# Wide attentions as one pipelined stage, and a packed last MLP chunk, in a two-layer decoder

**Profile.** How to read it: one execution, slowest core, us unless ns; L and a number is a source line. 1 busy time by engine, 2 the same in 40 slices (tenths; PEclk the granted TensorE clock), 3 DMA queues, 4 the chain that set the end, 5 groups by cost and what they waited for, 6 DMA issues and landing times. The chain is left out here.

```text
span 4712.5 us, 87906 instructions
## 1 busy us (share of the span) xinstructions
PE 4406.3 (94%) x31376; PEld 2762.0 (59%) x31376; DVE 2949.1 (63%) x10294; ACT 2639.7 (56%) x6827; POOL 1190.7 (25%) x757
## 2 busy tenths in 40 slices
PE   4778999898999899999999999999999999999995
PEld 2445666565666555666666666666666666666663
DVE  1341222377777687777777777777777777777762
ACT  1221222366666567666666666666666666666660
POOL 0000000000000054333333333333333333333320
PEclk9998999999999999999999999999999999999997
DMA  4000000100000100010101110111001100110001
GB/s 153 7 20 0 0 0 0 52 2 4 17 22 8 42 21 19 20 46 24 37 19 47 28 35 17 47 28 37 17 21 44 39 21 20 46 34 27 19 15 38
DMA packets 78629, 128.54 MB, mean 27 GB/s; under 512 B 13858, under 2 KB 48404, under 8 KB 77844
## 3 DMA queue, kind: packets, MB, share of 16 engines
q1 hardware_dynamic: 78228, 123.28, 9.0%
HBM read 68.74 MB, written 4.19 MB: 15 GB/s over the span
## 5 line engine op out<-in xcount | busy, mean ns | idle before, releaser
L454 PE MATMUL psum<-f_wqkv,f_xsT 128*128 128x512 f32 x2304 | 1075.1, 595 | 4.1 <-ACT f_raw L591 2.7
L806 POOL TENSOR_TENSOR f_raw<-f_rot 128x512 f32<-128x512 f32 x384 | 487.4, 1269 | 1776.2 <-DVE f_rot L666 1776.2
L605 ACT ACTIVATE f_prob<-f_prob,f_nb,f_rq 128x128 f32<-128x128 f32 x1536 | 740.2, 488 | 9.3 <-DVE f_nb L715 8.4
L707 DVE CUSTOM_DVE_ANT_0 f_prob<-psum,f_band 128x128 f32<-128x128 f32 x1536 | 355.8, 286 | 524.2 <-issue 410.1
L454 PEld LDWEIGHTS psum<-f_wqkv,f_xsT 128*128 128x128 f32 x2304 | 400.4, 191 | 322.1 <-issue 317.5
L553 PE MATMUL psum<-f_xnT,f_w 128*128 128x512 f32 (+1 forms) x1152 | 526.8, 597 | 1.9 <-ACT f_xnT L626 1.1
L811 POOL TENSOR_TENSOR f_rn<-f_ss,f_half_pow 128x32 f32<-128x32 f32 x96 | 522.2, 5439 | 11.2
L589 ACT ACTIVATE f_sq<-psum 128x512 f32<-128x512 f32 x384 | 229.4, 597 | 254.5 <-PE psum L454 254.4
L730 DVE TENSOR_SCALAR f_prob<-f_prob,f_rs 128x128 f32<-128x128 f32 x1536 | 351.6, 292 | 13.7 <-DVE f_rs L724 0.2
L553 PEld LDWEIGHTS psum<-f_xnT,f_w 128*128 128x128 f32 (+1 forms) x1152 | 198.2, 179 | 276.2 <-issue 273.6
L571 ACT COPY f_pT<-psum 128x512 f32<-128x512 f32 x192 | 111.5, 581 | 434.3 <-PE psum L434 434.3
(11 more groups left out here) (226 smaller groups left out, 7879.9 us busy)
## 6 DMA issues: line engine op xcount, KB each, us to landing
f_v_near<-f_v SPq DMA_DIRECT2D x168, 256.0 KB, 3.7
f_wqkv<-in_Wqkv SPq DMA_DIRECT2D x36, 512.0 KB, 5.8
w_moe_W<-in_L_ffn_W SPq DMA_DIRECT2D x2, 4096.0 KB
f_w<-in_W SPq DMA_DIRECT2D x6, 1364.0 KB, 5.6
f_wo<-in_Wo SPq DMA_DIRECT2D x6, 1024.0 KB, 6.6
f_xs<-x_all SPq DMA_DIRECT2D x24, 254.0 KB
h_mask_int<-in_mask_BxSxS_ik SPq DMA_DIRECT2D x16, 256.0 KB, 2.6
f_w<-in_W SPq DMA_DIRECT2D x6, 640.0 KB
```

Of the source, the lines that this page charges most:

```text
L454: mm = nc.tensor.matmul(ps.ap(step), xsT[:, c, t * P:(t + 1) * P], wqkv[:, c, i * HALF:(i + 1) * HALF], start=c == 0, stop=c == KC - 1)
L605: ex = nc.scalar.activation(pr, pr, ACT.Exp, bias=nb[:, t % 2, h:h + 1], scale=rq8[:, t, h:h + 1], accum_out=sums[:, t % 2, h:h + 1])
L707: red = nc.vector.tensor_tensor_reduce(prob[:, (4 * n + 2 * j + i) % 16, :], ps.ap(key)[:, j * P:(j + 1) * P], band[:, min(t, 1), :], 1.0, ...
L806: nc.gpsimd.tensor_tensor(raw[:, (4 * t + i) % 8, :], rot[:, n % 2, 0, :], rot[:, n % 2, 1, :], ALU.add).then_inc(rope_done, 1)
```

**Timings so far.**

- median of 3 runs: 4715.07 us
- the profiled execution's own time: 4714.29 us
- its span: 4712.5 us
- TensorE busy: 4406.3 us (94%)
- VectorE busy: 2949.1 us (63%)
- ScalarE busy: 2639.7 us (56%)
- GpSimd busy: 1190.7 us (25%)
- granted clock, mean: 0.984

**Reference program.**

```python
# layer 0, self attention (one head of 256, rotary tables folded in)
q = hidden @ Wq.T + bq; k = hidden @ Wk.T + bk; v = hidden @ Wv.T + bv
q = q * t + rotate_every_two(q) * t; k = k * t + rotate_every_two(k) * t
out = softmax(q @ k.T / sqrt(128)) @ v            # residual and layer norm follow
# layer 0, cross attention: q from x, k and v from ctx_1024, padding and causal mask
# layer 1, in each of 6 blocks: windowed attention of 16 heads of 64, then
hg = xn @ W1 + b1                                  # W1: (256, 2 * 682)
a, gate = split(hg, 2)
x = x + a * gelu(gate, approximate=False) @ W2 + b2   # W2: (682, 256)
```

**Patch.** The two wide stages become one stage, `stage_wide`, of eight bodies without a loop (four of self attention, four of cross attention). Each body's list of steps holds the attention of body j and, between its pieces, the transposes and projections of body j + 1 and the norm of body j - 1. qT, kT, v and the softmax's small tiles are doubled. The residual is added in place in x_all, and the copies xin, xb and y are gone. The first block loads ident and the first batch of x only; the other loads are issued by the wide stage. In the MLP stage the last chunks of both halves of W1 (42 columns each) share one stationary block of 128 columns, a at columns 0 to 41 and the gate at 64 to 105, so that one product `f1p` takes the place of `f1g 5` and `f1a 5`; the multiplication of that chunk on VectorE is the step `f1b`, at the front of step 15. GpSimd's copy of x ahead of the transposes is dropped; TensorE reads x_all.

```diff
+        def body():
+            early = {0: [("xt", 1, 0), ("xt", 1, 1)], 1: [("q", 1, 1)], 2: [("k", 1, 1)], 3: [("v", 1, 1)]}
+            late = {0: [("q", 1, 0)], 1: [("k", 1, 0)], 2: [("v", 1, 0)], 3: []}
+            for n in range(TB):
+                off = -1 if n == 0 else 0
+                yield from [("s", 0, n), ("max", 0, n), ("pt", off, n - 1), ("e", 0, n), *early[n],
+                            ("pv", off, n - 1), *late[n]]
+                if n == 1:
+                    yield from [("ln", -1), ("bias", 1)]
+                if n == 2:
+                    yield ("norm", -1)
+                if n == 3:
+                    yield ("mask", 1)
...
-                    sp.dma_start(x_all[:], ins["x"].rearrange("b (t p) d -> p (b t) d", p=P)
-                                 ).then_inc(landed["x"], 16)
-                    for st, dst, src in sorted(loads, key=lambda load: ORDER.index(load[0])):
-                        sp.dma_start(dst, src).then_inc(landed[st], 16)
-                    sp.wait_ge(landed["x"], 32)
+                    sp.dma_start(x_all[:, 0:S // P, :], x_tiles[:, 0:S // P, :]).then_inc(landed["x"], 16)
...
-            stage_wide_attention(nc, shared, "a0", a0, rope, cross=False)
-            stage_wide_attention(nc, shared, "x0", x0, None, cross=True)
+            stage_wide(nc, shared, a0, x0, rope, load_later)
...
+            def load_later(sp, load_source):
+                for st in ORDER:
+                    for of, dst, src in loads:
+                        if of == st:
+                            sp.dma_start(dst, src).then_inc(landed[st], 16)
+                    if st == "a0":
+                        sp.dma_start(x_all[:, S // P:, :], x_tiles[:, S // P:, :]).then_inc(landed["x_rest"], 16)
+                    elif st == "x0":
+                        load_source(0)
...
+                if n == N - 1:
+                    yield ("f1b", -1)
                 yield ("s", 0, n)
...
-                    4: [("xin", 1), ("tab", 1, 0)], 5: [("f2", -2, 2)], 6: [("f2", -2, 3)],
+                    4: [("tab", 1, 0)], 5: [("f2", -2, 2)], 6: [("f2", -2, 3)],
...
-                    14: [("f1g", -1, 4), ("f1g", -1, 5)],
-                    15: [("f1a", -1, 4), ("f1a", -1, 5), ("wo", 0, 2)]}.get(n, ())
+                    14: [("f1g", -1, 4), ("f1p", -1)],
+                    15: [("f1a", -1, 4), ("wo", 0, 2)]}.get(n, ())
...
+                    elif kind == "f1p":
+                        pe.wait_ge(ps.sem_drained(step), ps.before(step, it))
+                        for c in range(KC):
+                            mm = nc.tensor.matmul(ps.ap(step), w1[:, c, (HC - 1) * P:HC * P], xnT[:, c, :],
                                                   start=c == 0, stop=c == KC - 1)
                         mm.then_inc(ps.sem_filled(step), 1)
...
+                    elif kind == "f1b":
+                        key = ("f1p", off)
+                        dve.wait_ge(gate_ready, it + off + 1)
+                        nc.vector.scalar_tensor_tensor(
+                            out=hT[0:HREM, HC - 1, :], in0=ps.ap(key)[0:HREM], scalar=b1a[0:HREM, HC - 1:HC],
+                            in1=hT[0:HREM, HC - 1, :], op0=ALU.add, op1=ALU.mult).then_inc(ps.sem_drained(key), 1)
```

More of the change, by code:

```diff
@@ L103, in __init__ @@
         self.b1g = sb("b1g", [P, HC])
+        self.b1g_last = sb("b1g_last", [P, HC])
         self.qks = sb("qks", [P, 4, DH])
@@ L245, in stage_l1_ffn @@
         xn_ready = sem("xn_ready")
+        gate_ready = sem("gate_ready")
+        gaps_cleared = sem("gaps_cleared")
         x_ready = sem("x_ready")
@@ L410, in one_body @@
                     copy_near(ps, it, 1, 1)
-                if b == 0 and has(("f1a", -1, HC - 1)) and has(("s", 0, 0)):
-                    wait_drained(sp, ps, ("f1a", -1, HC - 1), it)
+                if b == 0 and has(("f1p", -1)) and has(("s", 0, 0)):
+                    wait_drained(sp, ps, ("f1p", -1), it)
+                    wait_drained(sp, ps, ("f1a", -1, HC - 2), it)
                     weights.load_w1(sp, l)
-                    announce(w1_weights, 80, l)
+                    announce(w1_weights, 128, l)
+            sp.wait_ge(gaps_cleared, 1)
             weights.load_w1(sp, 0)
@@ L442, in _ @@
                         c = step[2]
-                        pe.wait_ge(xin_ready, it + off + 1)
-                        transposes(step, it, [(t, xin[:, t, c * P:(c + 1) * P]) for t in range(TB)])
+                        pe.wait_ge(x_ready, it + off + 1)
+                        transposes(step, it, [(t, x_all[:, tile(it + off, t), c * P:(c + 1) * P]) for t in range(TB)])
                     elif kind == "qkv":
@@ L920, in stage_wide_attention @@
         rs_ready = sem("rs_ready")
[L921 to L932, removed]
+        biased = sem("biased")
@@ L933, in stage_wide_attention @@
+        full = list(body())
+        banks, ring = {}, 0
+        for step in full:
             kind = step[0]
-            if kind in banks:
-                for i in range(2):
-                    ps.fill(step + (i,), banks[kind][i])
+            if kind in ("xt", "pt"):
+                banks[step] = 2 + ring % 2
+                ring += 1
             elif kind == "s":
-                ps.fill(step, 4 + step[1] % 2)
-            elif kind == "pt":
-                ps.fill(step, 0 + step[1] % 2)
+                banks[step] = 4 + step[2] % 2
@@ L941, in stage_wide_attention, with cross, present @@
             elif kind == "pv":
-                ps.fill(step, 6 + step[1] % 2)
-        ps.finish(shared, NB)
+                banks[step] = 6 + step[2] % 2
+            elif kind in ("q", "k", "v"):
+                banks[step] = step[2]
+        def cross(j):
+            return j >= NB
+        def present(step, it):
+            j = it + step[1]
+            return 0 <= j < BODIES and (cross(j) or step[0] != "mask")
+        phases, ps = [], None
+        for it in range(-1, BODIES + 1):
+            ps = Psum(shared, it, ps, True)
+            steps = [step for step in full if present(step, it)]
+            for key, bank in banks.items():
+                if present(key, it):
+                    ps.fill(key, bank)
+            ps.finish(shared, 1)
+            phases.append((steps, ps, it))
@@ new lines, in wait_filled_two_ago, with wait_probs @@
+        def wait_filled_two_ago(eng, ps, kind, n, it):
+            if n >= 1:
+                key = (kind, -1 if n == 1 else 0, n - 2)
+                if key in ps.bank:
+                    wait_filled(eng, ps, key, it)
+            else:
+                wait_filled_in_last_body(eng, ps, (kind, 0, TB - 2), it)
+        def wait_probs(eng, ps, it, n):
+            if cross(it - (n < 0)):
+                eng.wait_ge(exp_ready, (it - NB) * TB + n + 1)
+            elif n < 0:
+                wait_drained_in_last_body(eng, ps, ("s", 0, TB - 1), it)
+            else:
+                wait_drained(eng, ps, ("s", 0, n), it)
@@ L949, in _, with load_source @@
         def _(sp):
[L950 to L957, removed]
+            def load_source(b):
+                sp.dma_start(srcT[:], w_cross["ctxT"][b].rearrange("(c p) s -> p c s", p=P)).then_inc(src_ready, 16)
+                sp.dma_start(mask_int[:], w_cross["mask"][b].partition_broadcast(P)).then_inc(mask_landed, 16)
+            load_later(sp, load_source)
+            for b in range(1, NB):
+                _, ps, it = phases[NB + b - 1]
+                wait_filled(sp, ps, ("v", 1, 1), it)
+                sp.wait_ge(keep_ready, b)
+                load_source(b)
         @block.tensor
@@ L962, in empty @@
                 pe.wait_ge(ps.sem_drained(key), ps.before(key, it))
[L964 to L970, removed]
+            for steps, ps, it in phases:
                 for step in steps:
-                    kind = step[0]
+                    kind, off = step[:2]
+                    j = it + off
+                    w, src = (w_cross, srcT) if cross(j) else (w_self, xT)
@@ new lines, in _ @@
+                        c = step[2]
+                        if c == 0:
+                            if cross(j):
+                                pe.wait_ge(x_ready, j - NB + 1)
+                            elif j == 0:
+                                pe.wait_ge(shared["x_first"], 32)
+                            elif j == 1:
+                                pe.wait_ge(shared["x_rest"], 16)
+                        empty(step, it)
+                        for t in range(TB):
+                            mm = nc.tensor.transpose(ps.ap(step)[:, t * P:(t + 1) * P],
+                                                     x_all[:, tile(j, t), c * P:(c + 1) * P], ident[:])
@@ new lines, in _ @@
+                        mm.then_inc(ps.sem_filled(step), 1)
+                    elif kind in ("q", "k"):
+                        e = step[2]
+                        if kind == "q" and e == 0:
+                            if j == 0:
```

(116 more changed lines are left out.)

358 lines of the change are left out of this document (141 added, 217 removed).

**Effect.** Run time went down by 3.6%.

The changed kernel takes 4545.82 us (median of 4 runs, 4543.69 to 4549.41). The kernel before took 4715.69 us in the same comparison. The ratio is 0.964, with a 95% interval of 0.9623 to 0.9657, so 170 us are gone. The profiled execution has a span of 4541.9 us against 4712.5. Two slow runs are left out of all medians here: one of 11350.98 us of the kernel with all loads in the first block, and one of 21431.81 us of the kernel before.

A forecast was written before the change was run, and what follows sets the result against it. TensorE was taken to set the pace, partly idle in the wide attentions and full in the MLP stage. Gains of 35 + 84 + 41 = 160 us, less 5 for clock dips, gave 4560 us, range 4540 to 4588.

The forecast's parts named there:

- Start: Before the first projection: with only ident and a quarter of x ahead of the barrier, it starts near 17 us, 35 gained.
- Wide attentions: Self and cross attention: seven bodies at 28.7 us, with first projections and last body 248 us instead of 332, 84 gained.
- The cause named for it: Wide attentions: the next body's projections between scores and transposed probabilities cover the softmax chain, leaving 1.5 us of waits a body.
- MLP stage: MLP bodies: the packed product removes four 512-column instructions of 0.43 us each, 1.7 us a body, 41 us over 24.
- No stall from the new multiplication: MLP step 15: the multiplication at its head waits on a gate ready about when the scores are; no new stall expected.
- The strongest way to end slower: Late code fetch on every engine, and the late multiplication delaying scores and bank reuse in 24 MLP bodies: near 4730 us.
- GpSimd's copy of x: Leaving out GpSimd's copies was held to be worth nothing, since nobody waited for them.
- 5 us taken off for clock dips: Whole kernel: 5 us subtracted from the summed gain of 160 us for clock dips.
- Late code fetch in straight-line code: Every engine: straight-line code fetched late, which with the late multiplication would eat all three gains, ending near 4730 us.

**Why the prediction was right, and where it was not.**

The main cause of the measured gain is that TensorE no longer waits for the softmax chain in the wide attentions. The stretch from their first projection to the expert stage fell from 332.0 to 244.2 us, 87.8 of the 170 us, and with ScalarE's order and the place of the projections both put back as before it took 335.4 us, still without the loop over the batches. The MLP stage gives 43.0 us, 48.3 from the packed product less about 5 at the stage's head, and the start 35.6 us, most of it from the loads that are issued later. The last 4.1 us lie in stages that the change doesn't touch. The changed kernel with only the last MLP chunk put back as two products took the old time there (1245.6 us), so they are no effect that can be put down to the change. They go with the clock: TensorE's granted clock was 0.50 for 44.1 us of these stages before and for 33.2 us after.

- **Start: 35 us forecast, 35.6 measured.** The reading held: the first barrier waited for SyncE, which was busy issuing until 46 us. With all loads issued in the first block again the kernel lost 32 us. About 3 of the 35.6 us have another source, for the most part ScalarE's table load and copy of x, 2.3 us, which the first transposes no longer wait for.
- **Wide attentions: 84 us forecast, 87.8 measured.** The seven bodies were forecast at 28.7 us each, 201 in all, and took 201.9. That they agree is in part luck: every body was sized as a self-attention body with 1.5 us of waits, while three of the four self-attention bodies took 27.2 us (the first 28.4), and the next three, of cross attention, 31.2, 29.5 and 31.2, with a wait of 2.0 us for the transposed x and half clock behind it in two of them. The first projections took 12.5 us and not 14, the last body and its norm 29.8 and not 33.
- **The cause named for it was only a part, the smaller one, and this is the step that failed.** The prediction credited the projections placed between the scores and the transposed probabilities, and didn't see that the new list of steps also turns ScalarE's order around: the copy of the last tile's transposed probabilities now stands ahead of the next exponential. With the projections moved to the end of a body and the new order kept, the stretch took 262.8 us; with the old order and the projections in between, 287.3; with neither, 335.4. Beside that 335.4 the order alone is worth 72.6 us, the projections in between alone 48.1, and both 91.2. The sum came out because a body was sized by TensorE's own work, and only the two together lead there: a self-attention body took 31.9 us with the order alone, 30.5 with the projections in between alone, and 27.2 with both.
- **MLP stage: 41 us forecast, 43.0 measured, by two errors that nearly cancel.** A body fell from 124.74 to 122.73 us, 2.01 and not 1.7, which is 48 us over 24 bodies; and about 5 us were lost at the head of the stage, which the prediction had at nothing. Between the start of the last a chunks and the start of the product with Wo lay 3.65 us for eight instructions, and lie 1.72 for four: 1.93 us, where four times the pitch of 0.43 is 1.72. What the rest is was not isolated. With the chunk as two products again, the body was back at 124.75 and the stage at 3060.5 us, 48.3 more than in the changed kernel but 5.3 more than in the kernel before too. At the head SyncE now waits until VectorE has cleared the unused columns of the packed block, before it issues W1 and behind it the save of x, and VectorE's first rotation came 12.1 us after the first projection, where it came 7.2 us after it. That this wait is the cause is read from the traces; no run takes it away.
- **No stall from the new multiplication: right.** It waits 0.85 us in the mean on VectorE for its gate in each body, and TensorE waits for nothing there. But this hung on its place, which the prediction took as harmless and not as needed. With the multiplication left behind that of chunk 4 the kernel took 4701.06 us, 155 us more, since the product with Wo takes the same PSUM bank. The packing without the move would have been a loss beside no packing (4594.86 us). The strongest way to end slower had this hold-up in it; the order of the steps is what kept it away.
- **GpSimd's copy of x: forecast at nothing, and in a body it was nothing.** Without it, but with two products, a body took 124.75 us against 124.74. Only the stage's very first transposes had waited for such a copy, and they come 1.0 us sooner after the norm ahead of them (4.98 us against 5.98).
- **5 us taken off for clock dips were not needed.** The clock still fell to half in places, but the granted clock in the wide stretch rose from 0.94 to 0.97, as waits went. The span shrank by 170.6 us where the forecast had 155: the difference is these 5 us, the 4.1 in the untouched stages, 3.8 in the wide attentions, 2.0 in the MLP stage and 0.6 at the start.
- **Late code fetch in straight-line code, the other half of the way to end slower, didn't come.** No body in the wide attentions or the MLP stage shows it: three of the four self-attention bodies take 27.2 us, which is what the forecast had for TensorE's work alone, and from 1650 to 4380 us in the MLP stage TensorE was busy 2729.26 of 2730 us.

**What to carry to other kernels.**

Read not only which engine waits but what stands ahead of the awaited instruction in its engine's list: turning two steps of ScalarE around was worth more here than filling TensorE's gaps, and cost nothing. When two products are merged, ask when the merged bank comes free, for its readers' places decide more than the saved instructions (155 us against 49). Size a pipelined stage by the busiest engine's pitch, body kind by body kind, and expect a slower clock behind waits of 2 us and more that are left on TensorE: here it came behind some of those of 2 us and all of those of 4. And when a block of weights gets padding, look at what its clearing holds up: here it was about 5 us at the head of a stage.

**What the runs showed of the hardware.**

With the packed chunk's multiplication left behind that of chunk 4, TensorE waited 3.98 us in each body of a stage that is otherwise full. After the wait the granted clock was 0.50 (1.2 GHz) for 5.6 us, and the product behind it took 6.44 us in place of 3.62. The wait so cost 6.8 us, 1.7 times its length, and 23 of them about 156 us. The Trainium skill describes this in "TensorE: Matmul & The Clock Gate", section "HAM oscillation — how this bites in real kernels": a wait that recurs between bursts puts the array back to half clock each time. The trace agrees: behind each of the 23 waits the granted clock was 0.50 or 0.51.

Shorter waits were followed by half clock too, but not each. In the self attention of the kernel before, where TensorE waited for 2.2 us at most, a product with v began after a wait of 2.04 us and took 3.68 us. The products with v before and after it, behind waits of 1.82 and 2.18 us, took 1.99. Two windows there, the second over the slow product:

```profile
146.30:152.50 6.20, 4.15 (x16) 2.70 (x16) 1.40 (x4) 1.36 (x3) 0.00 (x0) 1.00 0.00 0
152.50:155.70 3.20, 3.16 (x8) 2.54 (x9) 0.00 (x0) 0.00 (x0) 0.00 (x0) 0.52 0.00 0
```

The mean granted clock of the wide stretch went with the waits for the copied probabilities: 0.92 with 73.7 us of them (ScalarE's old order and the projections in one block), 0.94 with 58.4 (the kernel before), 0.96 with 46.4 (ScalarE's old order alone), 0.97 with 5.7 (the changed kernel, in which the transposed x was waited for as well, four times for 1.9 to 2.0 us). But it was 0.99 with 25.2 us of them (projections in one block, ScalarE's new order), where no such wait was above 1.1 us, so the sum of the waits alone does not give the clock.
